# Expert loop of a gated attention and mixture-of-experts kernel: the rows of the next block are turned between the gate and the linear product, and GpSimd gathers before it scatters

## The chip, the core and the metric

One core of a Trainium2 chip. The metric is the device time of one execution in microseconds. TensorE (PE) multiplies and transposes, VectorE (DVE) and ScalarE (ACT) work on tiles, GpSimd (POOL) issues the gathers and scatter-adds, SyncE (SP) issues the other DMAs.

## What is computed

```
x = x + tanh(g_xattn[0]) * xattn(layernorm(x), ctx, ctx)     # sigmoid scores, 8 batches of 256 x 512
x = x + tanh(g_ffn[0]) * ffn(layernorm(x), ...)

def ffn(x):                       # 2048 tokens, H = 512, 16 experts, top 4
    t = x * rsqrt(mean(x * x) + EPS) * norm_w
    G = softmax of the 4 largest of t @ gate_w.T + gate_b, zero elsewhere
    h = einsum('mh,eoh->emo', t, w1) + b1
    a, b = min(h[..., ::2], 7), clip(h[..., 1::2], -7, 7)
    act = a * sigmoid(1.702 * a) * (b + 1)
    y = einsum('emi,edi->emd', act, w2) + b2
    return x + einsum('me,emd->md', G, y)
```

All in float32. The changed part is the expert loop of `ffn`.

## The kernel before, in words

The first part attends batch by batch, writes the normalised rows t to `t_rows` and the rest of the output to `out_rows`, both in HBM, and builds for each expert a list of its tokens. The second part, the expert loop, goes through blocks of 128 tokens of one expert, numbered g over all experts: blocks 0 to 3 are written out ahead of the loop, and TensorE's 300 transposes of hidden rows, four to a block, make 75 blocks, 4 to 74 of them in the loop (`over_experts`, line 274, calls each engine's `block`).

A block goes like this. GpSimd gathers its 128 rows of `t_rows` into the one buffer `xg` (`gather`, L463). TensorE turns them with four transposes (`turn_rows`, L1183) into PSUM; ScalarE and VectorE split the turned rows into a high and a low part (`xt_hi`, `xt_lo`), with which each product takes three passes, 12 matmuls of 512 columns. The gate product (`gate_product`) and the linear product (`linear_product`) read them; VectorE and ScalarE make the activations `hid`. One step later TensorE turns `hid` (`turn_hidden`), splits as before, and makes the down product (`down`); VectorE adds the bias into `y_sb` (`out_rows`, L958). Another step later GpSimd multiplies `y_sb` by the tokens' gates into `y_out` (L485) and scatter-adds that to `out_rows` by an indirect DMA (L489): `add_rows`, L493, with `send`.

What is in flight is held by semaphores on single buffers. The gather for block g + 2 waits until the rows of block g + 1 are turned (`xt_mm`), since both use `xg`. The index copy of a scatter-add waits until the scatter-add before it has landed (`added`). VectorE's `out_rows` waits until GpSimd has read the `y_sb` before (`yo_ready`). `turn_rows` waits for its gather (`gathered`). ScalarE's copy of the turned rows waits for the end of the linear product (`b_mm`), which reads the same tile. Each engine's instructions run in the order in which its `block` writes them. The gathers of blocks 0 to 5 are issued ahead of the loop, that of block 5 last.

In the first three steps of an expert ScalarE and VectorE also split the next expert's weights (`split_hi`, `split_lo`, two pieces of 1024 columns a step); SyncE loads the weights of the expert after that piece by piece as buffers come free, and once per expert the bias (`load_bias`).

Around the change, GpSimd's `block` adds first and gathers then, but for expert 0, where it gathers first. TensorE's `block` has gate product, turning of hidden rows, linear product, turning of rows, down product.

Of the kernel before, what the change touches and what calls it, by code (L numbers as in the profile page):

```python
# [43 lines left out]
def gated_attention_moe(nc, x, ctx_k, ctx_v, gates_in, norm_w, gate_wt, gate_b, w_cat, b_cat, out):  # L44
# [24 lines left out]
    with ExitStack() as ctx:  # L69
# [176 lines left out]
        def wait_past(eng, s, value):  # L246

            if not isinstance(value, int) or value > 0:
                eng.wait_ge(s, value)  # L249
# [6 lines left out]
        def rows_of(g):  # L256

            if not isinstance(g, int):
                return xg
            return xg_second if g in (1, 4) else xg_third if g == 2 else xg  # L260
# [159 lines left out]
        def _(pool):  # L420
# [29 lines left out]
            def column(n):  # L450

                return pool.value_load(block_col[0:1, bass.ds(n, 1)], min_val=0, max_val=CAP + 2)
# [10 lines left out]
            def gather(g):  # L463

                c = column(g + 1)
                pool.wait_ge(gathered, DMA * (g - 3))
                pool.sem_inc(pool_gate, 1)
                pool.tensor_copy(gather_idx[:], lists[:, bass.ds(c, 1), 0]).then_inc(pool_own, 1)
                pool.wait_ge(xt_mm, 4 if isinstance(g, int) and g == 5 else g)
                pool.wait_ge(pool_own, g + 1)  # L470
                pool.sem_inc(pool_gate, 1)
                pool.indirect_dma_start(  # L472
                    out=xg[:].bitcast(F32), out_offset=None, in_=t_rows,
                    in_offset=bass.IndirectOffsetOnAxis(ap=gather_idx[:], axis=0)).then_inc(gathered, DMA)

            def send(n, listed):

                wait_past(pool, added, DMA * (n - 1))
                pool.sem_inc(pool_gate, 1)
                pool.tensor_copy(add_idx[:], listed[:, 0:1]).then_inc(index_set, 1)  # L480
                if not isinstance(n, int):
                    pool.wait_ge(gate_set, n)
                    pool.wait_ge(y_ready, n)
                    pool.sem_inc(pool_gate, 1)
                    pool.tensor_scalar(y_out[:], y_sb[:], add_gate[:, 0:1], None, ALU.mult).then_inc(yo_ready, 1)  # L485
                pool.wait_ge(index_set, n)
                pool.wait_ge(yo_ready, n)
                pool.sem_inc(pool_gate, 1)
                pool.indirect_dma_start(  # L489
                    out=out, out_offset=bass.IndirectOffsetOnAxis(ap=add_idx[:], axis=0),  # L490
                    in_=y_out[:], in_offset=None, compute_op=ALU.add).then_inc(added, DMA)

            def add_rows(n):  # L493

                listed = lists[:, bass.ds(column(n), 1), :].squeeze(1)
                pool.wait_ge(yo_ready, n - 1)
                pool.sem_inc(pool_gate, 1)
                pool.tensor_copy(add_gate[:], listed[:, 1:2]).then_inc(gate_set, 1)
                send(n, listed)
# [21 lines left out]
            pool.wait_ge(table_ready, 1)  # L521

            def block(e, parity, g, before, first, share):
                if isinstance(e, int) and e == 0:
                    gather(g + 2)
                    add_rows(before)
                else:
                    add_rows(before)
                    gather(g + 2)

            pool.sem_inc(gate_set, 2)
            gather(5)
            send(2, lists[:, 1, :])
            last = over_experts(pool, block)
            final = lists[:, bass.ds(column(last + 1), 1), :].squeeze(1)
            pool.tensor_copy(last_gate[:], final[:, 1:2]).then_inc(last_set, 1)
# [558 lines left out]
        def _(pe):  # L1095
# [81 lines left out]
            def turn(dst, src):  # L1177
                for k in range(KT):
                    c = slice(k * P, (k + 1) * P)
                    ins = pe.transpose(dst[:, c], src[:, c], ident_r[:])  # L1180
                return ins

            def turn_rows(g):  # L1183
                if isinstance(g, int) and g in (1, 4):
                    pe.wait_ge(second_in, DMA * (1 if g == 1 else 2))
                elif isinstance(g, int) and g == 2:
                    pe.wait_ge(third_in, DMA)
                else:
                    pe.wait_ge(gathered, DMA * ({0: 1, 3: 2}.get(g, g - 2) if isinstance(g, int) else g - 2))
                wait_past(pe, xt_ready, g)  # L1190
                turn(ps_x[:].bitcast(F32R), rows_of(g)).then_inc(xt_mm, 1)

            def turn_hidden(g):
                pe.wait_ge(hid_ready, g + 1)
                pe.wait_ge(ht_ready, g + 1)
                turn(ps_h[:].bitcast(F32R), hid_r).then_inc(ht_mm, 1)

            def product(dst, hi, lo, wh, wl, col, step):

                n = 0  # L1200
                for k in range(KT):
                    c = slice(col + k * step, col + k * step + 512)
                    for lhs, rhs in ((hi, wh), (hi, wl), (lo, wh)):
                        ins = pe.matmul(dst[:], lhs[:, k, :], rhs[:, c], start=n == 0, stop=n == 3 * KT - 1)  # L1204
                        n += 1
                return ins

            def down(g, parity):
                pe.wait_ge(ht_ready, g + 2)
                wait_past(pe, y_ready, g)  # L1210
                product(ps_y, ht_hi, ht_lo, w_hi[parity], w_lo[parity], W1COLS, H).then_inc(y_mm, 1)

            def gate_product(g, parity):
                pe.wait_ge(xt_ready, g + 1)
                wait_past(pe, a_ready, g)
                product(ps_a, xt_hi, xt_lo, w_hi[parity], w_lo[parity], 0, 2 * I).then_inc(a_mm, 1)

            def linear_product(g, parity):
                wait_past(pe, b_read, g)
                product(ps_b, xt_hi, xt_lo, w_hi[parity], w_lo[parity], I, 2 * I).then_inc(b_mm, 1)  # L1220

            def block(e, parity, g, before, first, share):
                if first:
                    pe.wait_ge(hi_ready, NPW * e + NP1)
                    pe.wait_ge(lo_ready, NPW * e + NP1)
                gate_product(g, parity)
                turn_hidden(before)
                linear_product(g, parity)
                turn_rows(g + 1)
                down(before, 1 - parity if first else parity)  # L1230
                if first:
                    pe.wait_ge(hi_ready, NPW * (e + 1))
                    pe.wait_ge(lo_ready, NPW * (e + 1))
# [63 lines left out]
            turn_rows(4)  # L1297

            last = over_experts(pe, block)
            keep_clock_up(2)  # L1300
            turn_hidden(last)
# [42 lines left out]
```

## Time and profile before

| what | value |
|---|---|
| runs | 868.56 us median of 3 (867.09 to 869.44) |
| profiled execution | 870.69 us, span 868.9 us |
| granted TensorE clock, mean of the span | 0.981 of full |
| TensorE busy | 831.3 us, 96% |
| VectorE busy | 582.6 us, 67% |
| GpSimd busy | 504.8 us, 58% |
| ScalarE busy | 319.8 us, 37% |

The profile is of one execution, with times in us from the start of its span; the execution's own time has some 2 us around the span. A matmul's duration there overlaps the next one's, so distances between starts tell more than durations. A merged row carries a count (x4), and its time is the sum or the stretch of its pieces. Names such as L1180 are lines of the kernel; L1180 turns both rows and hidden rows, L1204 is every matmul of the three products.

### The profile page before, as it was taken

Reading aid. Unit: us, or ns where it says so; the run is one execution under the profiler, and the core shown is the slowest. Engines: PE = TensorE matmul, PEld = TensorE weight load, DVE = VectorE, ACT = ScalarE, POOL = GpSimd, SP = SyncE. Lnnn points to the kernel's source line nnn. Section 1 sums busy time; section 2 is a strip of 40 time slices with the busy share of each in tenths; the row PEclk is TensorE's granted clock in tenths of the full one; section 3 lists DMA queues with packets and bytes.
Section 4 is the critical chain, followed back from the end, with each engine's and each line's share of the span. In section 5 each row is a group of like instructions: output and inputs, shape, how many; then the busy total and the mean of one; then the engine's idle time right before and its main releaser. Section 6 shows DMA issues by size and latency. Waiting matters only on the chain.

```text
span 868.9 us, 14829 instructions
## 1 busy us (share of the span) xinstructions
PE 831.3 (96%) x3832; PEld 639.6 (74%) x3833; DVE 582.6 (67%) x1137; ACT 319.8 (37%) x463; POOL 504.8 (58%) x525
## 2 busy tenths in 40 slices
PE   4999999989699999999999999999999999999994
PEld 2555555767588888888888888888888888888883
DVE  4376677674577777668768777685766858585652
ACT  3556775421334334133433423232332333232111
POOL 0033455553567666657667667576675757676563
PEclk8999999899899999999999999999999999999998
DMA  6554686425467666546657757464553747432323
GB/s 187 205 181 132 208 257 208 141 47 184 122 168 215 161 157 183 119 117 174 166 135 197 225 121 217 79 197 98 145 147 70 204 86 199 103 96 51 70 51 48
DMA packets 51077, 127.50 MB, mean 147 GB/s; under 512 B 8240, under 2 KB 12336, under 8 KB 51056
## 3 DMA queue, kind: packets, MB, share of 16 engines
q1 hardware_dynamic: 32048, 87.35, 30.3%
q0 software_dynamic: 19008, 39.93, 24.8%
q8 instruction: 7, 0.11, 0.0%
q14 instruction: 14, 0.11, 0.0%
HBM read 96.25 MB, written 31.00 MB: 146 GB/s over the span
## 4 chain that ended last, share of the span: by engine, by line
PE 72%; DMA 1%; issue 0%; POOL 0%; ACT 0%; DVE 0%; POOLq 0%; DVEq 0%; ACTq 0%
PE bank L1204 67%; PE bank L1180 5%; DMA xg<-t_rows,gather_idx 1%; PE bank L1240 0%; POOL out_rows L541 0%; ACT y_last L716 0%; DVE y_sb L961 0%; POOLq L277 0%; POOLq L279 0%; DVEq L249 0%; POOLq L544 0%; POOLq L540 0%; ACTq L715 0%
## 5 line engine op out<-in xcount | busy, mean ns | idle before, releaser
L655 ACT ACTIVATE ht_hi<-bank 128x512 fp32r<-128x512 f32 x75 | 44.9, 598 | 352.7 <-PE bank L1180 352.7
L485 POOL TENSOR_SCALAR y_out<-y_sb,add_gate 128x512 f32<-128x512 f32 x72 | 155.6, 2161 | 17.3 <-DVE y_sb L961 16.5
L489 POOL DMA_INDIRECT out_rows<-y_out,add_idx x74 | 121.7, 1645 | 62.3 <-POOL y_out L485 36.5
L472 POOL DMA_INDIRECT xg<-t_rows,gather_idx x72 | 85.4, 1187 | 80.0 <-issue 41.0
L1204 PE MATMUL bank<-w_hi_even,xt_hi 128*128 128x512 f32 x312 | 125.6, 403 | 2.0 <-DVE xt_lo L948 2.0
L439 POOL DMA_INDIRECT list_rows<-entry,place x64 | 64.5, 1008 | 102.1 <-DVE place L868 84.4
L1204 PE MATMUL bank<-w_hi_even,xt_lo 128*128 128x512 f32 x312 | 122.9, 394 | 0.0
L1204 PE MATMUL bank<-w_lo_even,xt_hi 128*128 128x512 f32 x312 | 121.9, 391 | 0.0
L954 DVE TENSOR_TENSOR ht_lo<-bank,ht_hi 128x512 fp32r<-128x512 f32 x75 | 51.9, 692 | 100.7 <-ACT ht_hi L655 100.6
L1204 PE MATMUL bank<-w_hi_odd,xt_hi 128*128 128x512 f32 x288 | 115.4, 401 | 1.1 <-DVE xt_lo L948 1.1
L1204 PE MATMUL bank<-w_hi_odd,xt_lo 128*128 128x512 f32 x288 | 113.0, 393 | 0.0
L1204 PE MATMUL bank<-w_lo_odd,xt_hi 128*128 128x512 f32 x288 | 112.0, 389 | 0.0
L977 DVE SCALAR_TENSOR_TENSOR up_b<-bank,bias 128x512 f32<-128x512 f32 x75 | 51.8, 691 | 67.5 <-PE bank L1204 67.5
L948 DVE TENSOR_TENSOR xt_lo<-bank,xt_hi 128x512 fp32r<-128x512 f32 x76 | 52.5, 691 | 29.4 <-ACT xt_hi L649 29.4
L1109 PE MATMUL bank<-k_sb,q 128*128 128x512 f32 x128 | 61.3, 625 | 11.2 <-ACT q L571 7.5
L665 ACT ACTIVATE up_s<-up_a 128x512 f32<-128x512 f32 x75 | 47.5, 633 | 65.7 <-DVE up_a L973 65.7
L1204 PEld LDWEIGHTS bank<-w_hi_even,xt_hi 128*128 128x128 f32 x312 | 58.9, 189 | 13.4 <-issue 2.4
L1204 PEld LDWEIGHTS bank<-w_hi_even,xt_lo 128*128 128x128 f32 x312 | 58.8, 189 | 13.2
L1204 PEld LDWEIGHTS bank<-w_lo_even,xt_hi 128*128 128x128 f32 x312 | 59.0, 189 | 11.4
L1204 PE MATMUL bank<-w_hi_even,ht_hi 128*128 128x512 f32 x156 | 64.3, 412 | 0.0
L649 ACT ACTIVATE xt_hi<-bank 128x512 fp32r<-128x512 f32 x76 | 45.4, 597 | 48.0 <-PE bank L1180 47.8
L1204 PEld LDWEIGHTS bank<-w_hi_odd,xt_lo 128*128 128x128 f32 x288 | 54.0, 188 | 12.0
(166 smaller groups left out, 1680.3 us busy)
## 6 DMA issues: line engine op xcount, KB each, us to landing
raw<-in_w SPq DMA_DIRECT2D x96, 512.0 KB, 4.6
bias<-in_b SPq DMA_DIRECT2D x16, 768.0 KB, 4.6
k_sb<-in_ctx SPq DMA_DIRECT2D x8, 512.0 KB, 3.9
v_sb<-in_ctx_t SPq DMA_DIRECT2D x8, 512.0 KB, 4.0
t_rows<-t_sb SPq DMA_DIRECT2D x8, 512.0 KB
out_rows<-base SPq DMA_DIRECT2D x8, 512.0 KB, 3.7
x_sb<-in_x SPq DMA_DIRECT2D x7, 512.0 KB
t_rows<-zeros SPq DMA_DIRECT2D x1, 2048.0 KB, 9.2
```

The source lines that it names most:

```text
L439: pool.indirect_dma_start(out=list_rows, out_offset=bass.IndirectOffsetOnAxis(ap=place[:, j, k:k + 1].bitcast(U32), axis=0), in_=entry[:, ...
L472: pool.indirect_dma_start(out=xg[:].bitcast(F32), out_offset=None, in_=t_rows, in_offset=bass.IndirectOffsetOnAxis(ap=gather_idx[:], axis= ...
L485: pool.tensor_scalar(y_out[:], y_sb[:], add_gate[:, 0:1], None, ALU.mult).then_inc(yo_ready, 1)
L489: pool.indirect_dma_start(out=out, out_offset=bass.IndirectOffsetOnAxis(ap=add_idx[:], axis=0), in_=y_out[:], in_offset=None, compute_op=A ...
L649: act.activation(xt_hi[:].rearrange("p k t -> p (k t)"), ps_x[:], ACT.Copy).then_inc(xt_hi_ready, 1)
L655: act.activation(ht_hi[:].rearrange("p k t -> p (k t)"), ps_h[:], ACT.Copy).then_inc(ht_hi_ready, 1)
L665: act.activation(up_s[:], up_a[:], ACT.Sigmoid, scale=ALPHA).then_inc(sg_ready, 1)
L948: dve.tensor_tensor(xt_lo[:].rearrange("p k t -> p (k t)"), ps_x[:], xt_hi[:].rearrange("p k t -> p (k t)").bitcast(F32), ALU.subtract).th ...
L954: dve.tensor_tensor(ht_lo[:].rearrange("p k t -> p (k t)"), ps_h[:], ht_hi[:].rearrange("p k t -> p (k t)").bitcast(F32), ALU.subtract).th ...
L977: dve.scalar_tensor_tensor(out=up_b[:], in0=ps_b[:], scalar=1.0, in1=bias[:, parity, I:2 * I], op0=ALU.add, op1=ALU.add).then_inc(b_read, 1)
L1109: ins = pe.matmul(ps_s[n % 3][:], q[:, j, n * P:(n + 1) * P], k_sb[:, j, :], start=j == 0, stop=j == J - 1)
L1204: ins = pe.matmul(dst[:], lhs[:, k, :], rhs[:, c], start=n == 0, stop=n == 3 * KT - 1)
```

## The change

TensorE's `block` turns the rows of block g + 1 right behind the hidden rows, ahead of the linear product. GpSimd's `block` gathers ahead of the scatter-add in every step, as it did for expert 0 alone. Nothing is added and nothing taken out.

```diff
             def block(e, parity, g, before, first, share):
-                if isinstance(e, int) and e == 0:
-                    gather(g + 2)
-                    add_rows(before)
-                else:
-                    add_rows(before)
-                    gather(g + 2)
+                gather(g + 2)
+                add_rows(before)
...
                 gate_product(g, parity)
                 turn_hidden(before)
+                turn_rows(g + 1)
                 linear_product(g, parity)
-                turn_rows(g + 1)
                 down(before, 1 - parity if first else parity)
```

TensorE, in the loop of expert 0, before: the turning of hidden rows (`hid_r`, into a PSUM bank) and, right behind it, the first three of the linear product's twelve matmuls.

```order
L1180 MATMUL bank<-ident_r,hid_r 128x128 [waits ht_ready,hid_ready]
L1180 MATMUL bank<-ident_r,hid_r 128x128 x3
L1204 MATMUL bank<-w_hi_even,xt_hi 128x512 [waits b_read]
L1204 MATMUL bank<-w_lo_even,xt_hi 128x512
L1204 MATMUL bank<-w_hi_even,xt_lo 128x512
```

Nothing stands between the two. Further on in the same step, the last matmul of the linear product, the turning of rows (`xg`) and the start of the down product.

```order
L1204 MATMUL bank<-w_hi_even,xt_lo 128x512
L1189 REGISTER_ALU
L1180 MATMUL bank<-ident_r,xg 128x128 [waits xt_ready,gathered]
L1180 MATMUL bank<-ident_r,xg 128x128 x3
L1204 MATMUL bank<-w_hi_even,ht_hi 128x512 [waits y_ready,ht_ready]
L1204 MATMUL bank<-w_lo_even,ht_hi 128x512
```

So before, the wait for the gather (`gathered`) stood between linear and down product. The first place now (line numbers are 4 lower).

```order
L1176 MATMUL bank<-ident_r,hid_r 128x128 [waits ht_ready,hid_ready]
L1176 MATMUL bank<-ident_r,hid_r 128x128 x3
L1185 REGISTER_ALU
L1176 MATMUL bank<-ident_r,xg 128x128 [waits xt_ready,gathered]
L1176 MATMUL bank<-ident_r,xg 128x128 x3
L1200 MATMUL bank<-w_hi_even,xt_hi 128x512 [waits b_read]
L1200 MATMUL bank<-w_lo_even,xt_hi 128x512
L1200 MATMUL bank<-w_hi_even,xt_lo 128x512
```

The turning of rows, with its wait for the gather, has moved ahead of all twelve matmuls of the linear product, and the down product follows that directly.

GpSimd, in a step inside an expert, before: the end of the scatter-add's part and the gather behind it, with the look-up of its list column (L452) between them.

```order
L480 COPY add_idx<-lists 128x1
L485 TENSOR_SCALAR y_out<-y_sb,add_gate 128x512 [waits gate_set,y_ready]
L489 DMA out_rows<-y_out,add_idx 2304x512 [waits index_set,yo_ready]
L452 ISA
L452 TENSOR_LOAD block_col
L452 ISA x2
L466 REGISTER_ALU
L468 ISA [waits gathered]
L468 COPY gather_idx<-lists 128x1
L469 REGISTER_ALU
L472 DMA xg<-t_rows,gather_idx 128x512 [waits xt_mm,pool_own]
```

Before, the gather's index copy and its DMA stood behind the scatter-add's DMA. The same step now.

```order
L468 COPY gather_idx<-lists 128x1
L469 REGISTER_ALU
L472 DMA xg<-t_rows,gather_idx 128x512 [waits xt_mm,pool_own]
L452 ISA
L452 TENSOR_LOAD block_col
L452 ISA x2
L496 REGISTER_ALU
L498 ISA [waits yo_ready]
L498 COPY add_gate<-lists 128x1
L249 REGISTER_ALU
L480 ISA [waits added]
L480 COPY add_idx<-lists 128x1
```

The gather, with its waits for the gather before and for the turning (`xt_mm`), has moved ahead of the index copy, the scaled rows and the scatter-add, and so ahead of their wait for `added`.

## Rows read from the trace of the kernel before

**Rows 1.** List of TensorE's waits: who waited for whom, us in all, times, longest.

```profile
PE bank L1180 <- DMA xg<-t_rows,gather_idx: 6.7, 1, 6.7
```

**Rows 2.** Chain that ended last, by time: start us, us, what.

```profile
235.76 0.75 PE bank L1180 x4
236.51 6.84 PE bank L1204 x24
...
498.41 5.57 PE bank L1204 x24
...
507.39 5.57 PE bank L1204 x24
```

**Rows 3.** Timeline of GpSimd: start us, us, instruction, [idle before it, what ended that].

```profile
210.61 0.18 POOL L468 CAST gather_idx<-lists 128x1 uint32 x1 [3.86 <-DMA xg<-t_rows,gather_idx]
212.27 0.99 POOL L472 DMA_INDIRECT xg<-t_rows,gather_idx  x1 [1.48 <-PE bank L1180]
...
222.49 0.36 POOL L480 CAST add_idx<-lists 128x1 uint32 x1 [2.81 <-DMA out_rows<-y_out,add_idx]
...
225.73 2.52 POOL L489 DMA_INDIRECT out_rows<-y_out,add_idx  x1 [0.83 <-POOL y_out L485]
...
229.33 1.02 POOL L472 DMA_INDIRECT xg<-t_rows,gather_idx  x1 [0.87 <-issue]
...
859.56 1.55 POOL L541 DMA_INDIRECT out_rows<-y_last,last_idx  x1 [2.72 <-ACT y_last L716]
```

**Rows 4.** Timeline of TensorE ahead of the loop and in its first step.

```profile
173.30 0.51 PE L1180 MATMUL bank<-ident_r,xg_third 128*128 128x128 f32 x4
173.65 0.24 PE L1275 MATMUL bank<-carry,ones_r 128*128 128x16 f32 x1
...
190.08 0.53 PE L1180 MATMUL bank<-ident_r,hid_r 128*128 128x128 f32 x4 [1.22 <-DVE hid L989]
191.44 0.75 PE L1180 MATMUL bank<-ident_r,xg 128*128 128x128 f32 x4 [0.83 <-DMA xg<-t_rows,first_idx]
...
204.97 0.49 PE L1204 MATMUL bank<-w_hi_even,xt_hi 128*128 128x512 f32 x1 [1.49 <-DVE xt_lo L948]
...
207.82 0.46 PE L1180 MATMUL bank<-ident_r,hid_r 128*128 128x128 f32 x4
208.12 0.46 PE L1204 MATMUL bank<-w_hi_even,xt_hi 128*128 128x512 f32 x1
208.42 0.39 PE L1204 MATMUL bank<-w_lo_even,xt_hi 128*128 128x512 f32 x1
...
210.96 0.46 PE L1180 MATMUL bank<-ident_r,xg 128*128 128x128 f32 x4
```

**Rows 5.** Stretches: from:to, length, each engine's busy us (instructions), granted clock, DMA share, GB/s.

```profile
191.30:194.70 3.40, 3.26 (x11) 2.68 (x12) 2.34 (x8) 0.60 (x1) 1.77 (x3) 0.50 0.65 88
...
203.20:204.97 1.77, 0.28 (x4) 0.14 (x3) 1.51 (x3) 0.60 (x1) 1.04 (x2) 1.00 1.02 400
```

**Rows 6.** Timeline of all engines in one later step.

```profile
503.81 0.46 PE L1180 MATMUL bank<-ident_r,hid_r 128*128 128x128 f32 x4
...
504.44 1.56 POOL L485 TENSOR_SCALAR y_out<-y_sb,add_gate 128x512 f32<-128x512 f32 x1
...
506.82 1.63 POOL L489 DMA_INDIRECT out_rows<-y_out,add_idx  x1 [0.82 <-POOL y_out L485]
...
509.53 1.18 POOL L472 DMA_INDIRECT xg<-t_rows,gather_idx  x1 [0.86 <-issue]
...
510.46 0.68 DVE L961 TENSOR_TENSOR y_sb<-bank,bias 128x512 f32<-128x512 f32 x1
```

**Rows 7.** GpSimd's DMA issues: count, median us from issue to landing.

```profile
out_rows<-y_out,add_idx POOLq DMA_INDIRECT x74, 4.8
xg<-t_rows,gather_idx POOLq DMA_INDIRECT x72, 3.6
```

**Rows 8.** Timeline of SyncE's queue.

```profile
225.81 0.35 SPq L313 DMA_DIRECT2D bias<-in_b  x1
```

## The prediction

> **What bounds the kernel now.** I read the page's engine table first: TensorE is busy nearly all the time and no other engine is, so what counts is where TensorE waits. The list of its waits names one long one in the expert loop: 6.7 us, once, for a gather of token rows [rows 1]. Then the chain that ended last: from that gather on it is TensorE alone, in equal steps. Two neighbouring steps start their stretch of 24 matmuls at 498.41 and 507.39, so a step is 8.98 us [rows 2]. Right behind the wait the chain is slow: a turning takes 0.75 us where it takes 0.30 elsewhere (207.82 to 208.12 [rows 4]), and 24 matmuls take 6.84 instead of 5.57 [rows 2]. The stall thus costs 6.7 + (0.75 - 0.30) + (6.84 - 5.57) = 8.4 us. The loop runs blocks 4 to 74, 71 steps, and 70 of them have no stall.
>
> Why that gather was late is read on GpSimd's timeline [rows 3]. The gather for block 6 went out at 212.27. The next step, the first of expert 1, began with the scatter-add and not with the gather: its index copy of 222.49 had waited 2.81 us for the scatter before it to land, its own scatter went out at 225.73 and took 2.52 us to issue, and only at 229.33 came the gather for block 7. TensorE was ready for it at about 229.0 and got it at 235.76, since it flew beside a bias load that SyncE had issued at 225.81 [rows 8]. Here the order on GpSimd is on the path.
>
> In the other steps it is not. In the step of [rows 6] the gather goes out at 509.53; even with the 6.4 us of flight of the late one it is there by 515.9, and the turning that needs it comes one step later, 3.14 us (207.82 to 210.96 [rows 4]) behind that of the hidden rows: 503.81 + 8.98 + 3.14 = 515.93. With the usual 3.6 us [rows 7] the room is nearly 3 us.
>
> **The change part by part.**
>
> *Gather ahead of the scatter-add (GpSimd).* No instruction is added. The gather for block g + 2 waits for the turning of block g + 1. In expert 1's first step it no longer stands behind the index copy of 222.49 and the scatter of 225.73. It goes out 1.3 us after that turning begins (210.96 to 212.27 [rows 3, 4]). With the new times below, the turning of block 6 is at about 221.1, so the gather is at about 222.4, lands at about 226, before the bias load can stand in its way, and is needed at about 230. The stall goes: **-8.4 us**. What is late next is the add behind it. Now the scaled rows are made 0.6 us after the turning of the hidden rows begins (503.81 to 504.44 [rows 6]); they move to about 3.5 us after it and are done 1.6 us later. VectorE writes its next output rows over their source at 510.46, 6.65 us after that turning, so 1.5 us of room are left. Cost 0, with the third rival as its bound.
>
> *Turning rows ahead of the linear product (TensorE).* In each of the 71 steps four transposes move ahead of twelve matmuls and are wanted 210.96 - 208.12 = 2.84 us earlier [rows 4]. From the second step on the gather is freed by as much, so the room stays. In the first loop step it does not stay: the gather for block 5 is issued ahead of the loop. It had just landed at 210.61 (GpSimd's copy had waited 3.86 us for it [rows 3]), 0.35 us before the turning at 210.96. Now that turning stands behind the one of 207.82, at 208.1, and the linear product and all else of TensorE is queued behind it. TensorE waits until about 210.5: **+2.4 us** (bounds 2.2 and 2.5).
>
> *The clock after that wait.* From 191.3 the granted clock was half (1.2 GHz) for 3.4 us [rows 5], after TensorE had waited 1.22 and 0.83 us shortly before; after one wait of 1.49 us, up to 204.97, it stayed full [rows 4, 5]. 2.4 us is above each of these and near the two together, so I take it that the clock falls. The slow stretch of [rows 2] had 3.4 us of that too and cost 1.27 us in matmuls, 0.45 in transposes: **+1.6 us** (bounds 0 and 1.7).
>
> *Two groups of transposes side by side.* Apart, a group and the matmul behind it take 208.42 - 207.82 = 0.60 us, of which 5.57 / 24 = 0.23 is the matmul [rows 2]: 0.37 [rows 4]. Where the program already has two groups side by side the second took 173.65 - 173.30 = 0.35 us [rows 4]. That is 0.02 us a step or 71 x 0.02 = 1.4; since the rows round to 0.01, bounds 0 and -2.0, and I take **-1.0 us**. What reads the turned rows hardly moves: ScalarE's copy still waits for the end of the linear product, which ends where the turning ended before.
>
> *The end.* In the last step GpSimd now adds block 73's rows behind a gather of padding, and block 74's add must wait for that scatter to land. The last step's turning of hidden rows falls 38 steps after that of [rows 6]: 503.81 + 38 x 8.985 = 845.2. Rows turned from 845.6, gather 846.9, scaled rows about 848.8, their scatter 2.4 later [rows 6] at 851.2, landed 4.8 later [rows 7] at 856.0, the next scaled rows 856.5, their scatter 858.9 to 860.5, and behind it the final scatter at about 860.8. It went out at 859.56 after waiting for ScalarE [rows 3]. **+1.1 us** (bounds 0 and 1.5).
>
> *Sum.* -8.4 + 2.4 + 1.6 - 1.0 + 1.1 = -4.3 us. Against the profiled execution of 870.7 us (span 868.9) that is 866.4; the median of the runs is 868.6, 2.1 below it, so the forecast is 864.3.
>
> **The rivals.**
>
> *The clock does not fall.* All else the same, -5.9: 862.7. For it: it stayed full after 1.49 us [rows 4, 5]. Against: the stretch at 191.3, where less waiting in all was enough.
>
> *Another stall takes its place.* In expert 1's second step the gather for block 8 goes out at about 231 and flies beside the bias load and weight loads, as that of 229.33 did. With the same 6.4 us of flight it lands near 237.5 and is needed near 239. If those loads hold it 4 to 6 us more, the gain is gone: about 868.5, no change. For it: such a flight has been seen, and the place comes back with each of the 14 experts whose bias is loaded in the loop. Against: none of the later bias loads made TensorE wait before [rows 1], and the gather now leaves earlier in its step. The Trainium skill (DMA: Bandwidth & Descriptors, Queues, rings and completion order) says that each DMA engine goes round-robin, packet by packet, between the queues that have work. By that rule the gather would have its part from the start and this rival would be off. The trace does not settle it: 6.4 us against a median of 3.6 [rows 7] shows that the parts are not free.
>
> *GpSimd becomes the bound (slower).* From scaled rows to the end of the gather GpSimd takes 509.53 + 1.18 - 504.44 = 6.3 us [rows 6], and at least 1.0 us of copies follows before the next scaled rows: 7.3 of 8.98. In the new order the scatter is issued while VectorE mixes the products and begins to split weights; such an issue took 2.52 us instead of 1.63 [rows 3, 6], which makes 8.2. If scaled rows and gather are held as long, it is 10.0, past the 8.98 from which it decides. Then output rows wait for scaled rows on VectorE, and TensorE for VectorE, in the steps that split weights, 3 for each of 14 experts; at half of that excess, 42 x 0.5 = 21 us: about 885. Against: nothing in the present order holds GpSimd that long step after step. The Trainium skill (SBUF — State Buffer, SBUF: two separate sides) has a rule against this change: while VectorE runs an instruction in a mode that takes the port pair it shares with GpSimd, GpSimd cannot write the descriptors of its DMAs. By it the scatter would be held in its new place for as long as such an instruction runs beside it, and the sum would stay as it is while the round stays below 8.98. The 2.52 us of [rows 3] are of that kind.
>
> *The change does not reach the stall.* If the gather for block 7 was late by the loads alone, its new place would not help. Against: it now leaves before the bias load, and the gather of 212.27, with no load beside it, was there in time. I count it with the second rival.
>
> **How the numbers follow.** Forecast 0.45 (864.3); clock stays full 0.26 (862.7); block 5's gather is there in time as well 0.04 (860.3); another stall 0.17 (866 to 870); GpSimd the bound 0.08 (872 to 885). The time is that of the first. About 0.3% (2.6 us) is what a measurement of this kernel can tell from no change: faster than 866.0 are the first three but for a little of the first, 0.73; same 0.18; slower 0.09. The range takes in the bounds of the first two and most of the fourth: 861.0 to 869.5.
>
> **What would show it.** TensorE's waits should hold no 6.7 us, but one of about 2.4 where it turns rows, near 208 to 210.5, with half the granted clock behind it or not; the step should be 8.96 to 8.98 us; the gather should leave GpSimd some 1.7 us after the turning of hidden rows begins, and the final scatter some 1 us later against the last step. I am wrong if rows are waited for in an expert's second step, if VectorE's output rows wait for scaled rows in most steps, or if the step is longer than 9.0 us.

## The result and the profile after

The changed kernel takes 882.7 us (median of 10 runs) against 869.4 us of the kernel before on the same chip: a ratio of 1.0145, with a 95% interval of 1.0123 to 1.0168. It is slower, where the prediction said 864.3 us, 861.0 to 869.5. The profiled execution took 885.28 us, 14.6 us more than that of before, and its span is 883.5 us. One of the ten executions took 957.2 us at the granted clock of the others (0.985), close to the 960.5 us of late_once in experiment 4; it has no trace and is left out of the ratio.

The page of the changed kernel: its span, its engine table and two rows of its 40 slices. The latter show how much of each slice TensorE was busy and which clock it was granted:

```profile
span 883.5 us, 14829 instructions
...
PE 830.5 (94%) x3832; PEld 641.0 (73%) x3833; DVE 583.2 (66%) x1137; ACT 317.5 (36%) x463; POOL 477.5 (54%) x525
...
PE   5999999988999999999999999989989898899993
PEclk9999999889999999999999999999999999999997
```

Apart from both ends and two slices around the first loop step, the dips in the PE row lie from the 30th slice (640 us) on; the granted clock is 1.00 from 540 to 862 us. The change did what it was to do at block 7 and lost more somewhere else. TensorE's waits, then VectorE's, in the form of [rows 1]:

```profile
PE bank L1176 <- DMA xg<-t_rows,gather_idx: 10.2, 11, 2.0
PE bank L1200 <- DVE ht_lo L950: 10.0, 7, 1.7
```

```profile
DVE y_sb L957 <- POOL y_out L485: 69.4, 28, 4.8
```

The one wait of 6.7 us of [rows 1] is gone. In its place are eleven waits for gathers of at most 2.0 us and seven for the low part of the hidden rows. VectorE waits 28 times for GpSimd's scaled rows: once in each of the steps of blocks 44 to 70, and once behind the last step. Such waits in most steps were named in the prediction as a sign of being wrong.

TensorE in the first loop step and behind it, as [rows 4]; then the stretches that answer to [rows 5]:

```profile
205.83 0.49 PE L1200 MATMUL bank<-w_hi_even,xt_hi 128*128 128x512 f32 x1 [1.49 <-DVE xt_lo L944]
...
208.66 0.46 PE L1176 MATMUL bank<-ident_r,hid_r 128*128 128x128 f32 x4
211.14 0.54 PE L1176 MATMUL bank<-ident_r,xg 128*128 128x128 f32 x4 [2.02 <-DMA xg<-t_rows,gather_idx]
211.51 0.47 PE L1200 MATMUL bank<-w_hi_even,xt_hi 128*128 128x512 f32 x1
...
217.05 0.39 PE L1200 MATMUL bank<-w_hi_odd,xt_hi 128*128 128x512 f32 x1
```

```profile
196.80:208.60 11.80, 10.31 (x48) 7.99 (x47) 4.54 (x8) 1.84 (x3) 3.00 (x4) 1.00 0.48 171
208.60:220.00 11.40, 9.38 (x49) 7.69 (x47) 5.16 (x8) 1.83 (x3) 4.78 (x6) 1.00 0.55 170
```

The wait for block 5's rows is there, 2.02 us. The granted clock behind it is 1.00 (2.4 GHz): it did not fall.

TensorE's turnings of hidden rows, one each step, around the place where the steps grow long (those that answer to [rows 2] for the length of a step):

```profile
549.58 0.46 PE L1176 MATMUL bank<-ident_r,hid_r 128*128 128x128 f32 x4
...
558.49 0.47 PE L1176 MATMUL bank<-ident_r,hid_r 128*128 128x128 f32 x4
...
567.40 0.46 PE L1176 MATMUL bank<-ident_r,hid_r 128*128 128x128 f32 x4
...
576.32 0.46 PE L1176 MATMUL bank<-ident_r,hid_r 128*128 128x128 f32 x4
577.55 0.54 PE L1176 MATMUL bank<-ident_r,xg 128*128 128x128 f32 x4 [0.78 <-DMA xg<-t_rows,gather_idx]
...
582.43 0.50 PE L1200 MATMUL bank<-w_hi_even,ht_hi 128*128 128x512 f32 x1 [1.52 <-DVE ht_lo L950]
...
588.03 0.46 PE L1176 MATMUL bank<-ident_r,hid_r 128*128 128x128 f32 x4
590.14 0.54 PE L1176 MATMUL bank<-ident_r,xg 128*128 128x128 f32 x4 [1.66 <-DMA xg<-t_rows,gather_idx]
```

Up to block 44 a step is 8.91 us (549.58 to 558.49 to 567.40). Then come steps of 11.7 us (576.32 to 588.03), and more like it: eleven steps of 9.8 to 12.0 us lie in blocks 45 to 63. The first matmul of block 44 starts at 564.67 and that of block 74 at 855.59, 290.9 us for 30 steps; at 8.914 they would take 267.4. So **23.5 us** are lost in long steps.

Where they begin is on GpSimd, at block 42, the first step of expert 10. ("Block 42's scatter" is the one that GpSimd sends in that step; it lands when the count `added` that tells of its end has come.) Its timeline, as [rows 3], with a normal first step (expert 9) ahead of it; then SyncE's queue, as [rows 8]:

```profile
508.15 1.57 POOL L485 TENSOR_SCALAR y_out<-y_sb,add_gate 128x512 f32<-128x512 f32 x1
510.56 2.07 POOL L489 DMA_INDIRECT out_rows<-y_out,add_idx  x1 [0.84 <-issue]
...
552.70 1.57 POOL L485 TENSOR_SCALAR y_out<-y_sb,add_gate 128x512 f32<-128x512 f32 x1
556.08 1.85 POOL L489 DMA_INDIRECT out_rows<-y_out,add_idx  x1 [1.81 <-issue]
...
564.10 0.54 POOL L480 CAST add_idx<-lists 128x1 uint32 x1 [2.72 <-DMA out_rows<-y_out,add_idx]
564.61 2.08 POOL L485 TENSOR_SCALAR y_out<-y_sb,add_gate 128x512 f32<-128x512 f32 x1
567.53 2.61 POOL L489 DMA_INDIRECT out_rows<-y_out,add_idx  x1 [0.84 <-POOL y_out L485]
...
576.94 0.18 POOL L480 CAST add_idx<-lists 128x1 uint32 x1 [4.53 <-DMA out_rows<-y_out,add_idx]
...
579.55 2.60 POOL L489 DMA_INDIRECT out_rows<-y_out,add_idx  x1 [0.85 <-POOL y_out L485]
```

```profile
512.63 0.34 SPq L313 DMA_DIRECT2D bias<-in_b  x1
...
557.18 0.34 SPq L313 DMA_DIRECT2D bias<-in_b  x1
...
568.83 0.33 SPq L310 DMA_DIRECT2D raw<-in_w  x1
...
580.85 0.33 SPq L310 DMA_DIRECT2D raw<-in_w  x1
```

In the normal first step the scatter-add's instruction ends at 510.56 + 2.07 = 512.63, and the bias load is issued at 512.63. Both come out within 0.02 us of one another in every first step of experts 1 to 9. At block 42 the scatter starts 1.81 us behind the scaled rows instead of 0.84 and ends at 557.93; the bias load goes out 0.75 us ahead of that end. This scatter lands 7.8 us after its start, where the median of all is 5.2 us (below) and the first steps of experts 1 to 9 have 5.1 to 5.6, and the next add's index copy waits 2.72 us for it. So its scaled rows and its scatter are late too, now by 2 us more, and this scatter ends (570.14) 1.3 us behind a weight load (568.83). The next one does the same (582.15, load at 580.85).

The queues of the DMA engines show what a load ahead of the scatter does. The queue rows for 557.9 to 560.4 us, right behind the end of block 42's scatter: queue, packets, MB, share of the 16 engines; then the queue row for 512.6 to 514.5 us, behind the scatter of the normal first step; then those of a long step, for 571 to 575 us; then the row of the whole span that answers to [rows 7]:

```profile
DMA packets 82, 0.50 MB, mean 202 GB/s; under 512 B 0, under 2 KB 0, under 8 KB 82
...
q1 hardware_dynamic: 82, 0.50, 87.6%
...
out_rows<-y_out,add_idx POOLq DMA_INDIRECT x1, 7.8
```

```profile
q0 software_dynamic: 78, 0.16, 75.3%
```

```profile
q1 hardware_dynamic: 215, 0.77, 54.7%
q0 software_dynamic: 145, 0.29, 45.3%
```

```profile
out_rows<-y_out,add_idx POOLq DMA_INDIRECT x74, 5.2
```

For 2.5 us only SyncE's queue (q1) moves packets, and GpSimd's (q0) none, though its scatter has been issued. In the normal first step it is the other way round: up to 514.5 GpSimd's queue alone moves packets, though the bias load was issued at 512.63. In the long step both queues move packets side by side, and the scatter of 567.53 lands after 9.2 us.

The kernel before, at block 42: GpSimd's scatter, then SyncE's bias load.

```profile
559.60 1.63 POOL L489 DMA_INDIRECT out_rows<-y_out,add_idx  x1 [1.76 <-issue]
```

```profile
565.22 0.34 SPq L313 DMA_DIRECT2D bias<-in_b  x1
```

There the scatter starts as late (1.76 us), but its instruction ends at 561.23, 4.0 us ahead of the bias load. In the first steps of experts 2 to 14 this lead was 2.8 to 5.0 us; the change has brought it to nothing. Only in expert 1's first step did the bias load come first before the change too: it was issued at 225.81 [rows 8], 2.4 us ahead of the end of the scatter of 225.73 [rows 3]. GpSimd's DMA issues from 225 to 229 us, as [rows 7]:

```profile
out_rows<-y_out,add_idx POOLq DMA_INDIRECT x1, 8.6
```

That scatter landed after 8.6 us, against 4.8 in the median [rows 7]. So the trace of the kernel before shows the harm once in the loop.

### The profile page after: what moved, and what is told of

Read it like the earlier page. It is cut to its first block and busy times, and to the rows that moved or that the text cites. A ratio compares the mean times of both kernels' runs of the same rounds, so it can differ in the third digit from the quotient of the medians.

```text
span 883.5 us, 14829 instructions
## 1 busy us (share of the span) xinstructions
PE 830.5 (94%) x3832; PEld 641.0 (73%) x3833; DVE 583.2 (66%) x1137; ACT 317.5 (36%) x463; POOL 477.5 (54%) x525
## 5 line engine op out<-in xcount | busy, mean ns | idle before, releaser
L489 POOL DMA_INDIRECT out_rows<-y_out,add_idx x74 | 150.6, 2035 | 66.8 <-issue 38.6
L472 POOL DMA_INDIRECT xg<-t_rows,gather_idx x72 | 73.3, 1018 | 116.1 <-PE bank L1176 89.8
L485 POOL TENSOR_SCALAR y_out<-y_sb,add_gate 128x512 f32<-128x512 f32 x72 | 119.1, 1654 | 5.0
L957 DVE TENSOR_TENSOR y_sb<-bank,bias 128x512 f32<-128x512 f32 x75 | 51.5, 686 | 69.4 <-POOL y_out L485 69.4
L1200 PE MATMUL bank<-w_hi_even,ht_hi 128*128 128x512 f32 x156 | 61.6, 395 | 4.4 <-DVE ht_lo L950 4.2
L468 POOL CAST gather_idx<-lists 128x1 uint32 x72 | 52.9, 735 | 23.7 <-issue 14.2
```

Source lines behind the costliest of these rows:

```text
L472: pool.indirect_dma_start(out=xg[:].bitcast(F32), out_offset=None, in_=t_rows, in_offset=bass.IndirectOffsetOnAxis(ap=gather_idx[:], axis= ...
L489: pool.indirect_dma_start(out=out, out_offset=bass.IndirectOffsetOnAxis(ap=add_idx[:], axis=0), in_=y_out[:], in_offset=None, compute_op=A ...
L957: dve.tensor_tensor(y_sb[:], ps_y[:], bias[:, parity, 2 * I:], ALU.add).then_inc(y_ready, 1)
```

## The experiments

Twelve kernels were run, each beside the kernel before; the ratios are to that. Theory A: the scatter-add in its new place, once late, comes behind SyncE's loads; the next add waits for its landing, and the lag keeps itself. Theory B: the rows are wanted too early, and the gathers make the long steps.

**1. Each half of the change alone.**

```diff
 turn_only, against the kernel before
                 turn_hidden(before)
+                turn_rows(g + 1)
                 linear_product(g, parity)
-                turn_rows(g + 1)
 gather_only, against the changed kernel
                 turn_hidden(before)
+                linear_product(g, parity)
                 turn_rows(g + 1)
-                linear_product(g, parity)
```

> TensorE's half of the change alone: rows turned ahead of the linear product; GpSimd adds first as in the kernel before. Theory A (the scatter-add's new place is to blame: it leaves GpSimd 8.3 us into the step, and once one is late it flies behind the bias load, the next add waits for its landing, and the lag is kept): without the new place no run of long steps; VectorE never waits for scaled rows. The step is 8.92 instead of 8.985, the one stall at expert 1 stays and is 2 to 3 us dearer, and in steps that split weights the gather, landing 11.9 to 12.4 us after the step's start, is wanted at 11.94, so 0 to 0.4 us are waited: 866 to 876, no step over 10 but the one stall. Theory B (rows are wanted too early, the gathers are to blame): as slow as the changed kernel, 880 or more, with steps of 11 to 12 us from block 44 on.

> GpSimd's half alone: gather ahead of the scatter-add in every step; rows turned behind the linear product as before. Theory A: the gather now waits for a turning 5.9 us into the step, so the scaled rows come about 9 us into it, after VectorE wants to write the next output rows at 9.4; VectorE waits for them in every step and the scatter leaves near 11.5, into the weight loads: long steps from the first experts on, slower than the changed kernel, 890 or more. Theory B: the stall at expert 1 is gone and nothing takes its place, 860 to 862.

TensorE's order alone takes 877.9 us, ratio 1.0099 (1.0073 to 1.0126). GpSimd's order alone takes 964.4 us, ratio 1.1107 (1.1075 to 1.1138). TensorE's waits of the first, then VectorE's of the second:

```profile
PE bank L1180 <- DMA xg<-t_rows,gather_idx: 12.3, 12, 7.4
```

```profile
DVE y_sb L957 <- POOL y_out L485: 211.7, 71, 5.4
```

With TensorE's order alone the stall stays, 7.4 us, and no other step behind the first is over 9.9 us: late gathers (theory B) cost a few tenths in a step and not 2 to 3 us. The time is still 2 us above the range of theory A; the steps are 9.08 us in the median, where it had 8.92. With GpSimd's order alone the gather waits for a turning that comes late, so the scatter starts 11.7 us into expert 1's first step and 11.5 us or more into every later one, amid the loads: steps of up to 14.4 us from expert 1 on. As an account of the long steps theory B falls. The two halves need one another.

**2. The bias load behind the scatter's landing.**

```diff
                 sp.wait_ge(y_ready, last_prev + 1)
+                sp.wait_ge(added, DMA * last_prev)
                 load_bias(e + 1, 1 - parity)
```

> The changed kernel, but SyncE issues an expert's bias load only when the scatter-add of that step has landed. Theory A: the late scatter at block 42 has no bias load to fly behind, the run of steps over 9 us does not start, and the 23 us lost between blocks 44 and 67 come back: 859 to 862. Theory B: as the changed kernel, 880 or more.

The profiled execution took 856.8 us (span 855.0). Behind block 4's its steps are 8.91 us, none long; block 42's scatter starts as late as before and lands after 5.1 us. But of four executions two took 856.8 and 859.1 us and two 873.5 and 875.0, so no ratio is given; theory A's 859 to 862 holds one of them, theory B's 880 or more none. Only the shortest has a trace. What the two long ones did isn't shown; the weight loads of an expert's later steps were not held back here.

**3. The kernel before with the gather first in one step, expert 1's first.**

```diff
-                if isinstance(e, int) and e == 0:
+                if isinstance(e, int) and (e == 0 or e == 1 and first):
                     gather(g + 2)
                     add_rows(before)
```

For this, experts 1 and 2 are written out ahead of GpSimd's loop over the experts; so they are in the kernels of experiments 4 and 5 with one late scatter.

> The kernel before with one difference: in the first step of expert 1 GpSimd gathers ahead of the scatter-add. Both theories: the 6.7 us wait and the slow stretch behind it go, every other step as before: 8 to 8.4 us less than the kernel before, 860 to 861. If the gather of block 7 was late by the loads alone, no change.

871.4 us, ratio 1.0035 (1.0015 to 1.0056): both theories missed. GpSimd's timeline:

```profile
223.08 2.53 POOL L492 DMA_INDIRECT out_rows<-y_out,add_idx  x1 [0.84 <-issue]
...
232.21 0.18 POOL L483 CAST add_idx<-lists 128x1 uint32 x1 [6.39 <-DMA out_rows<-y_out,add_idx]
...
238.47 1.02 POOL L475 DMA_INDIRECT xg<-t_rows,gather_idx  x1 [0.86 <-issue]
```

Block 7's gather now is in time, but the scatter of 223.08 lands 8.9 us later, behind the bias load; the next add waits 6.39 us for it, and block 8's gather, which here stands behind that add, leaves only at 238.47. The stall moves on by one block and grows to 9.1 us. It went only in kernels where the gather leads in every step.

**4. A first attempt to hold the loads back, and one late scatter.** GpSimd raises a count behind the scatter, and SyncE's bias load and weight loads of each step wait for it. This was put on the changed kernel and on the kernel before. In two more kernels GpSimd writes the scaled rows three times in expert 1's first step, which makes this one scatter 3.7 us late.

```diff
 loads_behind, before_behind, late_once_behind
                     in_=y_out[:], in_offset=None, compute_op=ALU.add).then_inc(added, DMA)
+                pool.sem_inc(issued, 1)
...
+                sp.wait_ge(issued, last_prev)
...
                 load_bias(e + 1, 1 - parity)
...
+                    if last_prev is not None and k % SHARE == 0 and k > 0:
...
+                        sp.wait_ge(issued, last_prev + k // SHARE)
...
                     load_raw(e + 2, [k])
 late_once, late_once_behind
+                    if late:
+                        for i in range(2):
+                            pool.tensor_scalar(y_out[:], y_sb[:], add_gate[:, 0:1], None, ALU.mult).then_inc(late_once, 1)
+                            pool.wait_ge(late_once, i + 1)
```

> The changed kernel, but SyncE issues the bias load and the weight loads of an expert's first three steps only once GpSimd has issued the scatter-add of that step (a count that GpSimd raises behind the scatter's instruction). Theory A (the long steps begin where a late scatter-add's packets come behind SyncE's loads, and go on because the end of the scaled rows releases scatter and loads together): block 42's scatter still leaves late (9.2 us into its step), but lands in 5 to 6.5 us; no step after the first is over 9.3 us; 857 us, 855 to 860, in every run. Theory C (the bias load of 6 KB rows is the harm by its size, whatever the order): scatters of first steps still land in over 7 us, long steps from block 44 on, 875 to 885.

> The kernel before with the same wait of SyncE's loads for the step's scatter-add, the gather behind the add as it was. Theory A: the stall of 6.7 us at block 7 (18.5 us step) goes, since the scatter of block 4 lands in about 5 us and block 7's gather no longer waits for it; some gathers of second and third steps still come late by up to 1 us: 860 to 863. Rival (the gather stands behind the add, and that alone makes it late): the stall stays within 1 us of its size, 866 to 870.

> The changed kernel with one delay: in expert 1's first step alone GpSimd writes the scaled rows three times instead of once, so that scatter-add leaves some 3.2 us later. Theory A (self-keeping): steps of 11 to 12 us come and go from block 6 or 7 on until the loads end at about block 67, at the rate of 1 us a block that blocks 44 to 67 of the changed kernel showed (23.5 us over 23 blocks): 900 to 960. Rival B (each late scatter is made up within its expert; what makes steps long belongs to the blocks from 42 on): 883 to 890, normal steps between blocks 10 and 42.

> The same single delay of 3.2 us, with SyncE's loads held until the step's scatter-add is issued. Theory A: the lag is lost within three steps since scatters land in 5 to 6.5 us; at most two steps over 9.3 us behind the delay, 858 to 864. If the lag is kept by GpSimd's own work and not by the order of the packets: 890 or more.

loads_behind: 882.7 us, 1.0168 (1.0143 to 1.0193). before_behind: 869.8 us, 0.9996 (0.9977 to 1.0015). Neither changed anything, and GpSimd's and SyncE's rows of loads_behind at block 42 say why:

```profile
551.78 1.87 POOL L497 DMA_INDIRECT out_rows<-y_out,add_idx  x1 [1.81 <-issue]
```

```profile
553.13 0.34 SPq L314 DMA_DIRECT2D bias<-in_b  x1
```

The scatter's instruction lasts until 553.65, yet the bias load went out at 553.13 although it waited for a count raised *behind* that instruction. The row of that count (L500, of GpSimd's sequencer, whose rows the profile lists apart as POOLq) starts at 551.6, ahead of the scatter's instruction at 551.78. So these runs do not test the order of the two: the wait held nothing.

late_once took 960.5 us, 1.1051 (1.1014 to 1.1089), at the upper end of what theory A gave. One scatter late by 3.7 us, in block 5's step, brings 40 steps over 9.3 us from block 7 to block 67; 39 scatters take over 7 us to land. The lag keeps itself, as theory A said. It is dearer than the 1 us a block that was estimated: its span of 957.5 is 102 us over that of the kernel without long steps of experiment 2. late_once_behind, whose wait holds nothing either, took 962.0 us, 1.1068 (1.1030 to 1.1107).

**5. The loads held until the scatter is written out.** The count is now raised by an instruction of GpSimd's own data path, a write of one element, which ends behind the scatter's instruction.

```diff
-                pool.sem_inc(issued, 1)
+                wait_past(pool, issued, n - 1)
+                pool.sem_inc(pool_gate, 1)
+                pool.memset(mark[:], 0.0).then_inc(issued, 1)
```

> The changed kernel, with SyncE's loads held until the scatter-add of the step is written out: GpSimd writes one element behind the scatter's instruction and counts that, where the earlier attempt counted as soon as the scatter had begun and so held nothing back (its bias load at block 42 was issued 0.5 us before the scatter's end, as without the wait). Theory A, made sharper by the traces: what counts is whether a load is issued before the scatter's instruction ends (bias load 0.0 us before its end in first steps that stay short, 0.75 us before it at block 42, weight loads 1.3 us before it in the long steps). Then block 42's scatter still leaves late (9.2 us into its step) but lands within 6.5 us, no step behind block 4's is over 9.3 us, and the time is 857 us, 855 to 860, in every run. If a late scatter lands in over 7 us although every load is issued behind its end, the theory falls: 870 or more.

> The single delay of 3.2 us at expert 1's first step, with the loads held until the scatter-add is written out. Theory A: the delayed scatter and those behind it land in 5 to 6.5 us, the lag is gone after at most four steps, 857 to 864. If GpSimd's own work keeps the lag: 890 or more.

loads_ordered: **856.6 us, 0.9875 (0.9836 to 0.9914)**, faster than both kernels; four of its six executions lie in the expected 855 to 860, the others took 854.3 and 861.6. late_once_ordered: 862.1 us, 0.9926 (0.9896 to 0.9956), against 960.5 with the same delay and no order. GpSimd's and SyncE's rows of loads_ordered at block 42:

```profile
550.06 1.84 POOL L498 DMA_INDIRECT out_rows<-y_out,add_idx  x1 [1.81 <-issue]
551.37 0.58 POOL L503 MEMSET mark<- 1x1 f32 x1
```

```profile
552.20 0.34 SPq L315 DMA_DIRECT2D bias<-in_b  x1
552.89 0.33 SPq L312 DMA_DIRECT2D raw<-in_w  x1
```

The scatter is as late as before (1.81 us), ends at 551.90, and the bias load follows at 552.20, 0.3 us behind it instead of 0.75 us ahead. It lands 5.1 us after its start. None of the 71 scatters of the loop takes more than 5.9 us, VectorE waits for scaled rows once (4.2 us, behind the last step) and not 28 times, and no step behind block 4's is over 8.9 us. In late_once_ordered the scatters land within 5.8 us and the lag is gone at block 8, at the price of one step of 13.4 us: block 8's gather, late as well, flew behind the loads for 7.6 us. The expectation had no such step. Between the changed kernel and loads_ordered nothing differs but this order and the write that makes it, and likewise between the two late ones: **that the loads go out before the scatter's instruction has ended is the cause**, shown by two pairs of kernels. Experiment 6 adds that a load of 0.1 MB in that place does no harm. The wait as written counts on each expert having at least three blocks, as here.

**6. A small bias load, in the same place.** The bias load of the loop fills 16 of 128 partitions; its rows in the other 112 partitions are left out, so only the times of this kernel can be used.

```diff
-                load_bias(e + 1, 1 - parity)
+                load_bias_small(e + 1, 1 - parity)
```

> The changed kernel with the bias load of the loop cut to 16 of 128 partitions (0.1 MB in place of 0.8 MB; the order of the loads is as it was). Theory A: at block 42 the small load lies ahead of the scatter, which then lands in about 5 us, the next add waits little, the scatter of block 43 keeps ahead of the weight loads: no long steps, 856 to 860. Rival C (the two weight loads of the step, issued 0.4 and 1.6 us behind the scatter's end, are what holds it): block 42's scatter still takes over 7 us, long steps from block 44 on, 875 to 885.

860.4 us, 0.9907 (0.9877 to 0.9936), at the upper end of theory A's range. The small load goes out 0.75 us ahead of the end of block 42's scatter, as in the changed kernel, the weight loads 0.4 and 1.6 us behind it. The scatter lands after 5.0 us and no long step follows. So the 0.8 MB of the bias load ahead of the scatter do the harm; a weight load 0.4 us behind its end does none.

**7. The kernel before with the same order of the loads.**

> The kernel before with SyncE's loads held until the step's scatter-add is written out: how much of the 11 us that the ordered changed kernel saves belongs to the wait alone. Theory A: block 4's scatter lands about 3 us behind its end and no longer 6 to 7 us behind it, but the loads are released at that end, ahead of the gather that the kernel before issues behind the add, so that block 7's gather lands late all the same; the stall stays at 4 to 7 us, the other steps at 8.98 us: 865 to 870. If the stall goes as well: 859 to 862, and the change's own order would be worth only the 0.07 us a step.

865.8 us, 0.9979 (0.9948 to 1.0009). TensorE's waits, then GpSimd's and SyncE's rows at expert 1's first step:

```profile
PE bank L1192 <- DMA xg<-t_rows,gather_idx: 7.5, 1, 7.5
```

```profile
221.49 2.52 POOL L498 DMA_INDIRECT out_rows<-y_out,add_idx  x1 [0.83 <-POOL y_out L494]
...
225.11 1.03 POOL L481 DMA_INDIRECT xg<-t_rows,gather_idx  x1 [0.87 <-issue]
```

```profile
224.32 0.35 SPq L315 DMA_DIRECT2D bias<-in_b  x1
```

The loads now come behind the scatter but ahead of block 7's gather (225.11), which takes 7.8 us to land, and the stall stays, at 7.5 us a little over what was expected. Expected were steps of 8.98 us; they are 8.92. The order of the loads alone is worth nothing that is clear of noise, the change alone costs 1.5%, both together save 1.2%.

## Why the prediction was wrong, by its own steps

*The stall at block 7, -8.4 us.* Right. In the trace block 44 began 8.3 us earlier after the change than before, although the first loop step began 0.86 us later and was 2.1 us longer: the stall is gone, and the steps are shorter.

*The wait for block 5's rows, +2.4 us.* Right in kind, 2.02 us in size, and the step is 2.1 us longer (11.22 us from 205.83 to 217.05).

*The clock after it, +1.6 us.* Wrong: it stayed full behind 2.0 us of waiting, and behind the 1.9 us of loads_ordered. The rival that the prediction gave 0.26 held here.

*Two groups of transposes side by side, -1.0 us.* The sign was right, the size too small, outside its bounds: a step is 8.91 us for 8.985, 0.07 us less, or 70 x 0.07 = 5 us. What the prediction worked out was right: from start to start, on average over blocks 20 to 39, both groups with the matmul behind each take 1.183 us before; after, both groups with the first matmul of the linear and of the down product take 1.165, 0.02 us less. The other 0.05 us lies in the plain matmuls, in the down product above all, where they start 0.2266 us apart and not 0.2309. That is not the order of the turnings alone: the kernel before with ordered loads has 0.2276 there and steps of 8.92 us. Why they are closer stays open.

*The end, +1.1 us.* The final scatter starts 18.1 us behind the last step's first matmul, before 17.0: +1.1 us. From there to the end of the span it is 0.5 us more, +1.6 in all.

*The step that failed* is this one: "What is late next is the add behind it. (...) Cost 0, with the third rival as its bound." It priced the move of the scaled rows against VectorE's output rows and found 1.5 us of room, which is about right: in a normal step VectorE doesn't wait. It did not follow the scatter-add that moves with them to SyncE's queue. In the first steps of experts 2 to 14 its instruction ended 2.8 to 5.0 us ahead of the bias load, and now it ends level with it; one late start of 1 us, which the kernel before has at block 42 too and hides, puts the load in front. From there the time lost is 23.5 us. The trace of before could have warned: the prediction put the long flight of block 7's gather down to the bias load of 225.81, but did not ask what that load did to the scatter of 225.73 beside it, which landed after 8.6 us. The sum with what was measured: -8.4 + 2.1 - 5.0 + 1.6 = -9.7, with the long steps +13.8, and with the 0.86 us by which the loop began later +14.7; the profiled executions differ by 14.6, the medians by 13.4.

*The rivals.* GpSimd did become the bound, on the side and in the range (872 to 885) that the third rival gave, but not by its mechanism. That was to be the time in which the scatter is issued. Its issue did grow, from 1.63 us [rows 6] to 2.07 in normal steps, where VectorE makes `up_u` and `hid` beside it, and to 2.6 in long ones, beside the splits of weights; beside `ht_lo`, `up_a` and `up_b`, which read a PSUM bank, it took 1.63 (592.28). The Trainium skill (SBUF — State Buffer, SBUF: two separate sides) lets one expect such growth, from a port pair that the two engines share; that it is this one is not shown. Normal steps have room for it. What takes GpSimd's round past the step is the wait of 2.7 to 5.1 us for the landing. The second rival had the right neighbour, the bias load, and the wrong victim: it looked at gathers, and the scatter-add was hit; no gather was waited for in an expert's second step. It was weighed against a rule of the Trainium skill (DMA: Bandwidth & Descriptors, Queues, rings and completion order), that each DMA engine goes round between the queues with work. The trace has both: from 571 to 575 us, 215 packets of SyncE's queue and 145 of GpSimd's side by side, and behind block 42's scatter 2.5 us with 82 packets of the one and none of the other. Whether the scatter's descriptors, its list of what to move, waited at the engines then or had not reached them is not shown.

**Left open:** why the scatter starts 1.8 us behind its scaled rows at block 42, the same in every kernel (1.76 to 1.81); and what the two long executions of experiment 2 did.

## What to carry to other kernels

When a step is moved, follow the DMAs that it issues to the transfers of the other queues at their new time, in every loop step in which those exist, and ask how long the next instruction that waits for their landing can wait. A margin that is exactly zero in the steps that go well is a fault that waits for one late step. Where two queues must keep an order, hold one by a count that an instruction on the other's data path raises, since a count raised by its sequencer can come before the work is done: in loads_behind it came 2.1 us before the end of the scatter's instruction.

## What was not expected of the hardware

- A load issued 0.75 us ahead of the end of a scatter-add's instruction made it land in 7.8 us; issued 0.3 us behind it, 5.1 us; level with that end, 5.1 to 5.6 us. So some 23 us of the kernel's time (0.9875 against 1.0145 of the kernel before, measured beside each) hang on about 1 us in one place.
- A lag of 3.7 us in one scatter kept itself alive for 60 blocks, since the same instruction's end (the scaled rows) releases the scatter and, by VectorE, the loads: 960.5 us against 862.1.
- A count that stands behind GpSimd's scatter in the program came 0.2 us before the scatter's instruction began and 2.1 us before it ended (loads_behind, block 42).
- A wait of 2.0 us on TensorE left the granted clock at 1.00, where 1.22 and 0.83 us with 0.5 us of work between them had been followed by 0.50 [rows 4, 5].
